# Perceiver block on one core: the order of the weight fills at the head, and three VectorE settings moved ahead of them

## The chip, the cores and the metric

The kernel runs on one core of a Trainium2 chip. The metric is the device time of one execution in microseconds (us); the median of three runs of the kernel before is 286.44 us (286.32 to 286.72).

## The reference, cut to what matters

One perceiver block in float32. Latents x (4 batches, 128 rows, 128 channels) read a context of 4 x 2048 rows through a mask, with 16 heads of 64; a local self-attention with 16 heads of 8 and a block of 8 experts follow. The change touches only what is prepared for the first attention:

```python
xn = layer_norm(x, g1, b1)
ln_lat = layer_norm(latents, g2, b2)
q = ln_lat @ Wq
kv = jnp.concatenate([xn, ln_lat], axis=1) @ Wkv
k, v = jnp.split(kv, 2, axis=-1)
...
weight = jnp.einsum('bhld,bhnd->bhln', q * scale, k * scale)
weight = jnp.where(full_mask[:, None, None, :], weight, neg)
weight = jax.nn.softmax(weight.astype(jnp.float32), axis=-1).astype(q.dtype)
out = jnp.einsum('bhln,bhnd->bhld', weight, v)
```

The mask lets through only the padding rows at the end of each context, so few of the 2048 rows of a batch are computed.

## The kernel before, in words

**No keys are computed.** The gain and the bias of the two layer norms are folded into the weights: a tile `gt` (128 x 2 x 128) holds diag(gain) with the bias as its last column, for the context (t=0) and for the latents (t=1). From it TensorE makes turned key weights (`wkT`), turned query weights (`wqT`) and value weights (`wv`). The product of query and key weights (`wqk`) is one 128x128 matrix for each head and t. `qq` = `wqk` times the turned, normalised latents (`zlT`) is then scored against the normalised context itself.

**A fill** is one such product: TensorE writes it into two of the eight PSUM banks, the pair being `e % 4` for fill number e, and raises `fill`. ScalarE copies it to f16 (the high part) and raises `hi` (line 1029, recorded at the helper's line 1019; for the last 16 fills line 1032, which adds the constant `level`). VectorE subtracts the high part from PSUM to get the low part and raises `lo` (`low(e)`, line 1324). All three engines take the fills in order of e; a pair of banks is free again when `lo` has reached e - 3.

There are 26 fills. Before: 0 and 1 the key weights (TensorE line 529, which waits for the two halves of the transfer of those weights), 2 the query weights (line 536), 3 the value weights of the context (line 519), 4 to 7 the weight products (line 560, 12 matmuls each), 8 the turned latents (line 571), 9 the value weights of the latents (line 519 again), 10 to 25 `qq` for each head (lines 549 to 551, six matmuls each). Fill 8 shares its banks with a small product (line 580) of `zlT` and `cw`, the last column of every `wqk`; it needs `cw`, which VectorE copies out of `wqk` after `low(7)` (line 1328).

**Around `low(7)`** VectorE copies `cw` (two copies), writes the constant `level` (512 on the last partition, 0 elsewhere; line 1331), and clears the last column of `wqk` (two clears, line 1333). The copies and clears raise `c_used` to 4, and TensorE waits for 4 ahead of line 580.

**Context statistics** (`context_moments(b)`, line 1345) of batch b stand in VectorE's queue after certain fills: batch 0 after fill 2, batch 1 after fill 7, batches 2 and 3 after fills 15 and 20. GpSimd waits for them and normalises the context rows (lines 352 to 388); when it is done with a batch, SyncE loads the next batch but one into the same half of the buffer `raw`.

**After the fills** come the maxima: for each batch TensorE scores all heads at the high parts (lines 634 and 648), VectorE reduces the scores to maxima (lines 1360 and 1405) in a table `mt`. Both tables are cleared (line 1390) between `low(25)` and the first reduction. Then follow the attention itself (lines 721 to 740 on TensorE; the scores once more through lines 549 to 551), the local attention, and the experts.

**SyncE's queue** at the head: mask, first half of the key weights (line 247), x (line 249), second half of the key weights, query weights (line 250), value weights (line 251), output weights.

Of the kernel before, what the change touches and what calls it, by code (L numbers as in the profile page):

```python
# [5 lines left out]
ALU = mybir.AluOpType  # L6
# [9 lines left out]
MASKED = -1e30  # L16
BARRED = -60000.0
LEVEL = 512.0
# [4 lines left out]
def perceiver_block(nc, x, ctxt, mask, gains, Wq, Wkv, Wout,  # L23
# [9 lines left out]
    HG = H // 2  # L33
# [14 lines left out]
    with ExitStack() as ctx:  # L48
# [3 lines left out]
        def sem(name):  # L52
# [127 lines left out]

        names = """mb_turned a_trh xp_done qk_split q_stacked k_stacked qk_fill v_fill v_hi v_lo bo_fill bo_done pads_done nb_done xb_done
            qk_32 mask_in x_in gb_in wk_in0 wk_in1 lat_scale wv_in wq_in wo_in late_in ctx_in0 ctx_in1
            const_done pool_fold fl_done cnt_done meta_done mb_done seq gt_done stat_ready rs_ready
            lat_ready fill hi lo c_done c_used ctx_rs z_ready zT_fill zT_copied slab_free q_scores q_max
            r_ready rT_done rT_copied row_set sc_ready exp_done p_ready pv_done t_hi t_lo u_done on_ready
            oT_fill oT_copied xo_done x1_done xT_fill xT_done ctx_bn z_full z_hi l_rows blank r_seq p_hi u_inv passed_dve
# [6 lines left out]
        ctx_rows = ctxt.rearrange("b (p c k) d -> b p k c d", p=NP, c=2)  # L193


        T_WK, T_WQ, T_WP, T_LT, T_QQ = 0, 2, 4, 8, 10
        T_WV = (3, 9)
        N_FILL = T_QQ + H

        WIDE = [slice(704 * k, 704 * k + 704) for k in range(3 * E * F // 704)]  # L200
# [20 lines left out]
        def prepared(e, part):  # L221

            src = ps[:, 2 * (e % 4):2 * (e % 4) + 2, :]
            flat = src.rearrange("p k n -> p (k n)")
            if e < T_WQ:
                return wkT[part][:, 1024 * e:1024 * e + 1024], flat
            if e == T_WQ:
                return wqT[:, part, :], flat
            if e in T_WV:
                return wv[:, part, T_WV.index(e), :, 0:DH], src.rearrange("p k (h d) -> p (k h) d", h=8)  # L230
            if e == T_LT:
                return zlT[:].rearrange("p a b l -> p (a b l)"), src[:, 0, :].bitcast(F16)
            if e < T_QQ:
                h = 4 * (e - T_WP)
                return (wqk[part][:, h:h + 4, :, :].rearrange("p (i k) t a -> p k i (t a)", k=2),
                        src.rearrange("p k (i n) -> p k i n", i=2))
            h = e - T_QQ
            return (qq[:, part, :, :, h * 128:h * 128 + 128],
                    src.rearrange("p t (b l) -> p t b l", b=B))
# [254 lines left out]
        def _(pe):  # L494
            def half(e, k):

                return ps[:, 2 * (e % 4) + k, :]
# [17 lines left out]
            def value_weights(t):  # L515

                e = T_WV[t]
                for k in range(2):
                    mm = pe.matmul(half(e, k), gt[:, t, :], wkv_s[:, INNER + k * 512:INNER + k * 512 + 512],
                                   start=True, stop=True)  # L520
                mm.then_inc(s["fill"], 1)

            blank(4)
            pe.wait_ge(s["gt_done"], 1)
            for p in range(HG):
                e = T_WK + p // 4
                if p % 4 == 0:
                    pe.wait_ge(s[f"wk_in{p // 4}"], 16)
                mm = pe.matmul(half(e, p // 2 % 2)[:, p % 2 * 256:p % 2 * 256 + 256],
                               wkv_s[:, p * 128:p * 128 + 128],  # L530
                               gt[:].rearrange("p t a -> p (t a)"), start=True, stop=True)
                if p % 4 == 3:
                    mm.then_inc(s["fill"], 1)
            pe.wait_ge(s["wq_in"], 16)
            for p in range(HG):
                mm = pe.matmul(half(T_WQ, p // 4)[:, p % 4 * 128:p % 4 * 128 + 128],
                               wq_s[:, p * 128:p * 128 + 128], gt[:, 1, :], start=True, stop=True)
            mm.then_inc(s["fill"], 1)

            pe.wait_ge(s["wv_in"], 16)  # L540

            pe.wait_ge(s["meta_done"], 1)
            pe.wait_ge(s["mb_done"], 1)
            value_weights(0)
            number, before, pairs, pairs_before = counts(pe)

            def three(dst, ah, al, bh, bl):
# [2 lines left out]
                pe.matmul(dst, ah, bl, start=False, stop=False)  # L550
                return pe.matmul(dst, al, bh, start=False, stop=True)  # L551

            for e in range(T_WP, T_LT):
                pe.wait_ge(s["lo"], max(T_WQ + 1, e - 3))
                for i in range(2):
                    p = 2 * (e - T_WP) + i
                    for k, m in ((0, 0), (0, 1), (1, 0)):
                        for r in range(2):
                            own = slice(64 * r, 64 * r + 64)
                            mm = pe.matmul(half(e, r)[:, i * 256:i * 256 + 256],  # L560
                                           wqT[own, k, p * 128:p * 128 + 128],
                                           wkT[m][own, p * 256:p * 256 + 256], start=k + m == 0, stop=k == 1,
                                           skip_group_check=True)
                mm.then_inc(s["fill"], 1)

            pe.wait_ge(s["lat_ready"], 1)
            pe.wait_ge(s["lo"], T_LT - 3)
            for hl in range(2):
# [5 lines left out]
            value_weights(1)  # L574

            pe.wait_ge(s["hi"], T_LT + 1)
            pe.wait_ge(s["c_used"], 4)
            for b in range(B):
                for k, m in ((0, 0), (0, 1), (1, 0)):
                    mm = pe.matmul(half(T_LT, 1)[:, 32 * b:32 * b + 32], zlT[:, k, b, :],  # L580
# [5 lines left out]
            for h in range(H):  # L586
                e = T_QQ + h

                pe.wait_ge(s["lo"], e - 3)
                for t in range(2):  # L590
                    mm = three(half(e, t), wqk[0][:, h, t, :], wqk[1][:, h, t, :], latT[0], latT[1])
                mm.then_inc(s["fill"], 1)
# [417 lines left out]
        def _(act):  # L1010
# [7 lines left out]
            def copy(o, i):  # L1018
                return act.activation(o, i, ACT.Copy)  # L1019
# [4 lines left out]
            for e in range(T_QQ):  # L1024
                act.wait_ge(s["fill"], e + 1)
                if e == T_WV[0]:

                    act.wait_ge(s["pool_fold"], 4)
                copy(*prepared(e, 0)).then_inc(s["hi"], 1)
            for e in range(T_QQ, N_FILL):  # L1030
                act.wait_ge(s["fill"], e + 1)
                act.activation(*prepared(e, 0), ACT.Identity, bias=level[:]).then_inc(s["hi"], 1)  # L1032
# [200 lines left out]
        def _(dve):  # L1233
# [81 lines left out]
            def low(e):  # L1315

                dve.wait_ge(s["hi"], e + 1)
                if e == T_LT:

                    dve.wait_ge(s["c_done"], 1)  # L1320
                    dve.tensor_copy(c32.rearrange("p b t h -> p (b t h)"), ps[:, 1, 0:32 * B]).then_inc(s["lo"], 1)
                    return
                o, i = prepared(e, 1)
                dve.tensor_tensor(o, i, prepared(e, 0)[0], ALU.subtract).then_inc(s["lo"], 1)  # L1324
                if e == T_LT - 1:
                    dve.wait_ge(s["lo"], e + 1)
                    for k in range(2):
                        dve.tensor_copy(cw[:, k, :, :], wqk[k][:, :, :, 127].rearrange("p h t -> p t h")
                                        ).then_inc(s["c_used"], 1)
                    dve.wait_ge(s["c_used"], 2)  # L1330
                    dve.tensor_scalar(level[:], ident[:, 127:128], LEVEL, None, ALU.mult)
                    for k in range(2):
                        dve.memset(wqk[k][:, :, :, 127], 0.0).then_inc(s["c_used"], 1)

# [13 lines left out]
                    ins.then_inc(s["ctx_bn"], 1)  # L1348


            after = {T_WQ: 0, T_LT - 1: 1, T_QQ + 5: 2, T_QQ + 10: 3}
            for e in range(N_FILL):
                low(e)
                if e in after:
# [31 lines left out]
                dve.scalar_tensor_tensor(out=rhl[:, 1, :, :], in0=r32[:], scalar=LEVEL + SHIFT / XSCALE, in1=rhl[:, 0, :, :],  # L1386
                                         op0=ALU.add, op1=ALU.subtract).then_inc(s["r_ready"], 1)

            for k in range(2):
                dve.memset(mt[k], 2 * MASKED).then_inc(s["r_seq"], 1)  # L1390
            dve.wait_ge(s["r_seq"], 2)
            for b in range(B):
                n, off = pairs(b), pairs_before(b)
# [273 lines left out]
```

## Time and profile before

| | |
|---|---|
| median of 3 runs | 286.44 us (286.32 to 286.72) |
| the profiled execution's own time | 287.09 us |
| its span | 285.0 us (2.09 us lie around it) |
| mean granted TensorE clock in it | 0.888 |
| TensorE busy | 242.8 us (85%) |
| VectorE busy | 213.2 us (75%) |
| ScalarE busy | 129.8 us (46%) |
| GpSimd busy | 123.3 us (43%) |

How to read it: the busy times are sums over stages with different limits, so no engine's share tells what a change at the head is worth. That is read from the chain of waits and from the order in time of the first 46 us. DVE is VectorE, ACT ScalarE, POOL GpSimd, PE TensorE, SP SyncE; a q behind a name is that engine's instruction queue.

### The profile page before, as it was taken

To read this page: it belongs to the slowest core of one execution; us is meant where nothing else is said; L and a number is where in the kernel's file an instruction comes from. 1 tells how busy PE (TensorE), PEld (TensorE's weight loads), DVE (VectorE), ACT (ScalarE), POOL (GpSimd) and SP (SyncE) were. 2 spreads that over 40 slices of the span, in tenths; PEclk is the share of its full clock that TensorE was granted. 3 is DMA by queue.
4 is the path that set the end of the run, shared out by engine and by line. 5 is a ranking of instruction groups with operands and counts; after the bars stand their busy time and mean duration, and the time that the engine had idled before them with its cause. 6 is when DMAs were issued, how large, how long until landed. Compare 5 with 4: busy or idle time off the path is not lost.

```text
span 285.0 us, 6886 instructions
## 1 busy us (share of the span) xinstructions
PE 242.8 (85%) x2127; PEld 132.8 (47%) x2127; DVE 213.2 (75%) x369; ACT 129.8 (46%) x210; POOL 123.3 (43%) x209
## 2 busy tenths in 40 slices
PE   6979995775878999999999999999888775499994
PEld 3644442442343245555445535355356654244553
DVE  5797999999979757666765655657576886569984
ACT  2586883002020564564545445554453557325540
POOL 3777387799400354433534355445600400104541
PEclk9999998555555899999999999999999999559998
DMA  5601108000000010000000000000000000000000
GB/s 159 212 3 37 37 0 305 2 1 2 0 5 0 2 43 10 3 1 2 0 0 0 0 0 2 0 0 2 0 1 3 5 2 2 0 0 2 0 3 37
DMA packets 5705, 6.31 MB, mean 22 GB/s; under 512 B 1584, under 2 KB 4784, under 8 KB 5552
## 3 DMA queue, kind: packets, MB, share of 16 engines
q1 hardware_dynamic: 5536, 5.98, 6.6%
q8 instruction: 15, 0.25, 0.4%
q14 instruction: 10, 0.08, 0.1%
q10 hardware_dynamic: 144, 0.00, 0.0%
HBM read 5.65 MB, written 0.26 MB: 21 GB/s over the span
## 4 chain that ended last, share of the span: by engine, by line
PE 40%; DVE 30%; issue 14%; POOL 6%; ACT 5%; DVEq 2%; DMA 2%; SPq 0%; POOLq 0%; ACTq 0%
DVE reg L1405 5%; PE ps L549 5%; PE ps L550 4%; PE ps L551 4%; POOL reg L438 4%; DVE qq L1324 4%; PE ps L648 4%; PE ps L695 3%; PE ps L737 3%; DVE reg L1434 3%; PE ps L739 3%; PE ps L738 3%; DVE reg L1440 2%; DVE zcT L1324 2%; PE ps L712 2%
## 5 line engine op out<-in xcount | busy, mean ns | idle before, releaser
L438 POOL CAST reg<-reg 128x512 f16<-128x512 f32 x64 | 50.0, 783 | 77.7 <-PE ps L739 54.1
L1434 DVE TENSOR_TENSOR reg<-reg 128x512 f16<-128x512 f32 x64 | 44.5, 706 | 34.7 <-POOL reg L438 34.7
L1072 ACT ACTIVATE reg<-ps,reg 128x512 f32<-128x512 f32 x48 | 31.5, 686 | 23.3 <-DVE reg L1434 17.7
L648 PE MATMUL ps<-zcT,qq 128*128 x96 | 24.2, 414 | 11.3 <-DVE reg L1405 6.2
L1405 DVE TENSOR_REDUCE reg<-ps 128x1024 f32 x24 | 28.3, 1218 | 2.8 <-PE ps L648 2.2
L1019 ACT ACTIVATE reg<-ps 128x512 f32<-128x512 f32 (+2 forms) x18 | 11.6, 665 | 40.0 <-PE ps L617 32.9
L1077 ACT ACTIVATE reg<-ps 128x1024 f16<-128x1024 f32 x16 | 16.4, 1024 | 17.6 <-PE ps L695 15.0
L1440 DVE SCALAR_TENSOR_TENSOR reg<-ps,reg 128x1024 f16<-128x1024 f32 x16 | 19.5, 1220 | 5.9 <-ACT reg L1077 5.9
L648 PEld LDWEIGHTS ps<-zcT,qq 128*128 128x128 f16 x96 | 10.9, 133 | 23.5 <-DVE reg L1405 12.6
L1019 ACT ACTIVATE qq<-ps 32x144 f32<-32x144 f32 (+7 forms) x38 | 15.2, 418 | 14.4 <-PE ps L787 3.7
L737 PE MATMUL ps<-reg,zc 128*128 128x512 f16 x48 | 18.3, 381 | 2.6 <-DVE reg L1434 2.4
L1032 ACT ACTIVATE qq<-ps,level 128x1024 f16<-128x1024 f32 x16 | 17.8, 1114 | 4.9 <-PE ps L551 4.9
L489 POOL TENSOR_TENSOR zc<-zc 128x512 f16<-128x512 f32 x10 | 11.6, 1160 | 19.0 <-ACT zc L1019 19.0
L1324 DVE TENSOR_TENSOR qq<-ps,qq 128x1024 f16<-128x1024 f32 x16 | 18.9, 1221 | 1.2 <-ACT qq L1032 0.9
L443 POOL TENSOR_TENSOR rsl<-rsl,neghalf 128x3 f32<-128x3 f32 (+1 forms) x4 | 2.8, 710 | 38.2 <-DVE rsl L1261 38.2
L549 PE MATMUL ps<-qq,zcT 128*128 128x512 f16 (+1 forms) x48 | 18.2, 379 | 0.1
L738 PE MATMUL ps<-reg,zc 128*128 128x512 f16 x48 | 18.2, 379 | 0.0
L739 PE MATMUL ps<-reg,zc 128*128 128x512 f16 x48 | 18.2, 379 | 0.0
L551 PE MATMUL ps<-qq,zcT 128*128 128x512 f16 (+1 forms) x48 | 18.2, 379 | 0.0
L550 PE MATMUL ps<-qq,zcT 128*128 128x512 f16 (+1 forms) x48 | 18.2, 379 | 0.0
L1072 ACT ACTIVATE reg<-ps 128x512 f32<-128x512 f32 x16 | 9.6, 597 | 12.8 <-DVE reg L1434 8.2
L695 PEld LDWEIGHTS ps<-wv,reg 128*128 128x128 f16 x384 | 12.4, 97 | 4.6 <-issue 2.1
(250 smaller groups left out, 539.8 us busy)
## 6 DMA issues: line engine op xcount, KB each, us to landing
reg<-in_L_ffn_w SPq DMA_DIRECT2D x1, 2112.0 KB, 9.0
raw<-in_ctx SPq DMA_DIRECT2D x6, 128.0 KB, 2.1
reg<-in_L_xattn_Wkv SPq DMA_DIRECT2D x2, 256.0 KB, 4.8
reg<-in_L_xattn_Wq SPq DMA_DIRECT2D x1, 512.0 KB, 6.1
reg<-in_L_xattn_Wkv SPq DMA_DIRECT2D x1, 512.0 KB, 6.9
wo_s<-in_L_xattn_Wout SPq DMA_DIRECT2D x1, 512.0 KB, 8.1
xs<-in_x SPq DMA_DIRECT2D x1, 256.0 KB, 5.0
qq<-reg SPq DMA_DIRECT2D x16, 4.0 KB, 1.8
```

Of the source, the lines that this page charges most:

```text
L438: pool.tensor_copy(ph[:, k, :], p32[:, k, :]).then_inc(s["p_hi"], 1)
L549: pe.matmul(dst, ah, bh, start=True, stop=False)
L550: pe.matmul(dst, ah, bl, start=False, stop=False)
L551: return pe.matmul(dst, al, bh, start=False, stop=True)
L648: mm = pe.matmul(bank[:, m * 256:m * 256 + 256], query(4 * k + 2 * j + m, 0), keys, start=m == 0, stop=m == 1, skip_group_check=True)
L737: pe.matmul(d, z[0], ph[:, k, :], start=alone, stop=False, skip_group_check=True)
L738: pe.matmul(d, z[0], pl[:, k, :], start=False, stop=False, skip_group_check=True)
L1019: return act.activation(o, i, ACT.Copy)
L1072: act.activation(p32[:, k, :], ps[:, k, :], ACT.Exp, bias=bias, scale=XSCALE).then_inc(s["exp_done"], 1)
L1324: dve.tensor_tensor(o, i, prepared(e, 0)[0], ALU.subtract).then_inc(s["lo"], 1)
L1405: dve.tensor_reduce(mt[b % 2][:, bass.ds(i + 2, 1), 4 * k:4 * k + 4].rearrange("p o h -> p (o h)"), ps[:, w:w + 2, :].rearrange("p k (h n) ...
L1434: dve.tensor_tensor(pl[:, k, :], p32[:, k, :], ph[:, k, :], ALU.subtract).then_inc(s["p_ready"], 1)
```

## The change

It renumbers the fills and moves three settings.

- The query weights become fill 1 and the second key weights fill 2. TensorE so waits for the query weights' transfer first.
- The weight products become fills 3 to 6, the value weights of the context fill 7. The turned latents stay fill 8, the latents' value weights fill 9, `qq` fills 10 to 25.
- The first two weight products wait for `lo` of 2, the last two for 3. Value weights (fill 7) wait for `lo` of 4.
- `cw` is copied and `wqk` cleared after `low(6)`. Line 580 waits for the two copies alone; the first `qq` waits for the clears.
- `level` and both clears of the maxima's table are written ahead of `low(0)`; ScalarE waits for a new semaphore `level_set` ahead of fill 10.
- The statistics of batch 1 move from behind `low(7)` to behind `low(9)`.

```diff
-        T_WK, T_WQ, T_WP, T_LT, T_QQ = 0, 2, 4, 8, 10
-        T_WV = (3, 9)
+        T_WK, T_WQ, T_WP, T_LT, T_QQ = (0, 2), 1, 3, 8, 10
+        T_WV = (7, 9)
...
-            for p in range(HG):
-                e = T_WK + p // 4
-                if p % 4 == 0:
-                    pe.wait_ge(s[f"wk_in{p // 4}"], 16)
-                mm = pe.matmul(half(e, p // 2 % 2)[:, p % 2 * 256:p % 2 * 256 + 256],
...
+            def key_weights(k):
+
+                pe.wait_ge(s[f"wk_in{k}"], 16)
+                for p in range(4):
+                    c = (4 * k + p) * 128
+                    mm = pe.matmul(half(T_WK[k], p // 2)[:, p % 2 * 256:p % 2 * 256 + 256], wkv_s[:, c:c + 128],
+                                   gt[:].rearrange("p t a -> p (t a)"), start=True, stop=True)
+                mm.then_inc(s["fill"], 1)
+
+            key_weights(0)
             pe.wait_ge(s["wq_in"], 16)
...
-
-            pe.wait_ge(s["wv_in"], 16)
+            key_weights(1)
 
             pe.wait_ge(s["meta_done"], 1)
             pe.wait_ge(s["mb_done"], 1)
-            value_weights(0)
             number, before, pairs, pairs_before = counts(pe)
...
-            for e in range(T_WP, T_LT):
-                pe.wait_ge(s["lo"], max(T_WQ + 1, e - 3))
+            for e in range(T_WP, T_WP + 4):
+
+                pe.wait_ge(s["lo"], T_WK[(e - T_WP) // 2] + 1 if e >= T_WP + 2 else T_WQ + 1)
...
+            pe.wait_ge(s["wv_in"], 16)
+            pe.wait_ge(s["lo"], T_WV[0] - 3)
+            value_weights(0)
             pe.wait_ge(s["lat_ready"], 1)
...
-            pe.wait_ge(s["c_used"], 4)
+            pe.wait_ge(s["c_used"], 2)
...
                 pe.wait_ge(s["lo"], e - 3)
+                if h == 0:
+                    pe.wait_ge(s["c_used"], 4)
...
+            act.wait_ge(s["level_set"], 1)
             for e in range(T_QQ, N_FILL):
...
-                if e == T_LT - 1:
+                if e == T_WP + 3:
                     dve.wait_ge(s["lo"], e + 1)
...
                     dve.wait_ge(s["c_used"], 2)
-                    dve.tensor_scalar(level[:], ident[:, 127:128], LEVEL, None, ALU.mult)
...
-            after = {T_WQ: 0, T_LT - 1: 1, T_QQ + 5: 2, T_QQ + 10: 3}
+            dve.tensor_scalar(level[:], ident[:, 127:128], LEVEL, None, ALU.mult).then_inc(s["level_set"], 1)
+            for k in range(2):
+                dve.memset(mt[k], 2 * MASKED).then_inc(s["r_seq"], 1)
+            after = {T_WK[1]: 0, T_WV[1]: 1, T_QQ + 5: 2, T_QQ + 10: 3}
...
-            for k in range(2):
-                dve.memset(mt[k], 2 * MASKED).then_inc(s["r_seq"], 1)
             dve.wait_ge(s["r_seq"], 2)
```

The tile of destination of each fill is chosen by its new number in the same way (two hunks of `prepared`, not shown).

## Rows read from the trace of the kernel before

**Rows 1.** The page: its first line.
```profile
span 285.0 us, 6886 instructions
```

**Rows 2.** Chain of waits, head and maxima's start: start us, us, what.
```profile
10.40 2.36 DVE reg L1324 x2
...
15.93 4.63 DVE zcT L1324 x4
20.58 0.61 DVE cw L1328 x2
...
22.26 0.23 PE ps L549
...
39.62 5.77 DVE qq L1324 x5
45.40 0.36 DVE reg L1390 x2
...
46.04 1.24 DVE reg L1360
```

**Rows 3.** Timeline of TensorE, head: start us, us, line, operation, count, idle before it.
```profile
6.22 3.62 PE L529 MATMUL ps<-gt,reg 128*128 128x256 f32 x16
...
9.68 1.95 PE L536 MATMUL ps<-gt,reg 128*128 128x128 f32 x16
...
14.00 2.79 PE L560 MATMUL ps<-reg,zcT 64*128 64x256 f16 x48 [0.66 <-DVE zcT L1324]
...
17.30 0.61 PE L571 MATMUL ps<-identh,zl 128*128 128x128 f16 x8 [0.50 <-DVE zcT L1324]
...
18.34 1.99 PE L519 MATMUL ps<-reg,gt 128*128 128x512 f32 x4 [0.43 <-DVE zcT L1324]
...
21.81 0.45 PE L580 MATMUL ps<-cw,zlT 128*128 128x32 f16 x12 [1.49 <-DVE zcT L1333]
```

**Rows 4.** Timeline of ScalarE, head.
```profile
11.66 1.02 ACT L1019 ACTIVATE zcT<-ps 128x1024 f16<-128x1024 f32 x1 [0.76 <-PE ps L536]
...
14.87 3.77 ACT L1019 ACTIVATE reg<-ps 128x1024 f16<-128x1024 f32 x4 [0.46 <-PE ps L560]
...
24.90 1.11 ACT L1032 ACTIVATE qq<-ps,level 128x1024 f16<-128x1024 f32 x1 [0.18 <-PE ps L551]
```

**Rows 5.** Timeline of VectorE, head.
```profile
13.87 0.49 DVE L1345 BATCH_NORM_STATS2 st<-raw  x2
...
21.21 0.15 DVE L1331 TENSOR_SCALAR level<-ident 128x1 f32<-128x1 f32 x1
...
22.67 1.22 DVE L1324 TENSOR_TENSOR wv<-ps,wv 128x1024 f16<-128x1024 f32 x1
...
24.75 1.23 DVE L1324 TENSOR_TENSOR qq<-ps,qq 128x1024 f16<-128x1024 f32 x1 [0.86 <-ACT qq L1032]
...
38.84 0.86 DVE L1345 BATCH_NORM_STATS2 st<-raw  x4
```

**Rows 6.** Issue of the query weights on SyncE's queue, and the DMA issues' median time to landing.
```profile
2.76 0.43 SPq L250 DMA_DIRECT2D reg<-in_L_xattn_Wq  x1
...
reg<-in_L_xattn_Wq SPq DMA_DIRECT2D x1, 512.0 KB, 6.1
```

**Rows 7.** Timeline of GpSimd: the last step of batch 1.
```profile
28.49 0.67 POOL L388 TENSOR_TENSOR zc<-raw,zc  x1 [0.18 <-POOL zc L386]
```

**Rows 8.** Busy time by stretch: us, PE, PEld, DVE, ACT, POOL (instructions), granted clock, DMA share, GB/s.
```profile
94.00:95.00 1.00, 1.00 (x4) 0.42 (x3) 0.81 (x3) 0.23 (x1) 0.00 (x0) 0.53 0.03 4
...
254.00:256.00 2.00, 2.00 (x9) 0.61 (x8) 1.83 (x9) 0.00 (x0) 0.00 (x0) 0.66 0.00 0
```

**Rows 9.** Chain of waits at the attention's first scores and at the experts' first products.
```profile
94.66 0.42 PE ps L549
95.08 0.22 PE ps L550
...
252.28 0.43 PE ps L550
```

More of the change, by code:

```diff
@@ L182, in perceiver_block @@
             qk_32 mask_in x_in gb_in wk_in0 wk_in1 lat_scale wv_in wq_in wo_in late_in ctx_in0 ctx_in1
-            const_done pool_fold fl_done cnt_done meta_done mb_done seq gt_done stat_ready rs_ready
+            level_set const_done pool_fold fl_done cnt_done meta_done mb_done seq gt_done stat_ready rs_ready
             lat_ready fill hi lo c_done c_used ctx_rs z_ready zT_fill zT_copied slab_free q_scores q_max
@@ L224, in prepared @@
             flat = src.rearrange("p k n -> p (k n)")
-            if e < T_WQ:
-                return wkT[part][:, 1024 * e:1024 * e + 1024], flat
+            if e in T_WK:
+                c = 1024 * T_WK.index(e)
+                return wkT[part][:, c:c + 1024], flat
             if e == T_WQ:
@@ L232, in prepared @@
                 return zlT[:].rearrange("p a b l -> p (a b l)"), src[:, 0, :].bitcast(F16)
-            if e < T_QQ:
+            if e < T_WP + 4:
                 h = 4 * (e - T_WP)
@@ L524, in _ @@
             pe.wait_ge(s["gt_done"], 1)
-            for p in range(HG):
-                e = T_WK + p // 4
-                if p % 4 == 0:
-                    pe.wait_ge(s[f"wk_in{p // 4}"], 16)
-                mm = pe.matmul(half(e, p // 2 % 2)[:, p % 2 * 256:p % 2 * 256 + 256],
[L530 to L533, printed above, removed]
+            def key_weights(k):
[6 more added lines that the diff above has]
+            key_weights(0)
             pe.wait_ge(s["wq_in"], 16)
```

## The prediction

> **What bounds the kernel now.** I read the page first for the span, 285.0 us [rows 1]; the execution itself took 287.09 us, so 2.09 us lie around the span. Then I read the chain of waits over the first 60 us, since the change touches only what happens there. It shows four stretches [rows 2]. From 10.40 us VectorE is the chain: seven low parts at 1.16 to 1.20 us each with a short break, up to the copies of `cw` at 20.58. Then TensorE waits for the clears, the small product passes, and from 22.26 us TensorE is the chain for the first six `qq` fills. After that VectorE is it again: five low parts in 5.77 us from 39.62 on end at 45.39. Last come the two table clears at 45.40 and the first reduction at 46.04. The timeline of TensorE shows the same from the other side: 1.49 us idle ahead of line 580, 0.43 to 0.66 us ahead of three earlier steps [rows 3]. ScalarE was never late except behind TensorE [rows 4]. VectorE was idle 0.86 us once, ahead of the first `qq` low part at 24.75 [rows 5].
>
> So a head that reaches the first `qq` matmul sooner is worth what it saves, as long as VectorE can follow, and whatever is taken off VectorE between 45.39 and 46.04 is worth itself.
>
> **Fills 0 to 2.** The query weights were issued at 2.76 us and took 6.1 us to land: 8.86 us [rows 6]. TensorE is done with the first key half at 6.22 + 3.62 / 2 = 8.03 us [rows 3], so it now stands idle for 0.83 us. I start line 536 at 9.1 us: 0.24 us for the semaphore and a first weight load that no matmul hides. From its first matmul to its eviction on ScalarE went 11.66 - 9.68 = 1.98 us [rows 3, 4], so `hi(1)` is 11.08 to 12.10 us. Second key half: half of 3.62 us behind it, so `hi(2)` is 12.89 to 13.91.
>
> VectorE writes `level` (0.15 us [rows 5]) and clears two tables (0.36 us [rows 2]) ahead of `low(0)`, which so runs 10.88 to 12.06 us instead of from 10.40. I cost these 0.5 us at nothing: `low(1)` could not start before 12.10 anyway, because of the query weights. If that cover were gone, they would cost up to 0.5 us. `low(1)` ends at 13.3, `low(2)` waits for 13.91 and ends at 15.1 us, the statistics of batch 0 (0.49 us [rows 5]) at 15.7. Before, the same two steps ended at 14.4: the low part left out in between (fill 3, value weights, 1.2 us) pays for this lateness.
>
> **Fills 3 to 6.** The first weight product needs `lo` of 2, at 13.3 us; from its first matmul to its eviction 14.87 - 14.00 = 0.87 us [rows 3, 4]. So ScalarE makes `hi(3)` by 15.3, ahead of VectorE at 15.7, and four evictions in 3.77 us [rows 4] stay ahead. The four low parts take 4.63 us [rows 2]: 15.7 to 20.3 us, where before they ended at 20.56. `cw` is copied by 20.9.
>
> **To the first `qq` matmul.** This is now TensorE's chain. `low(3)` ends at 16.85; value weights 1.9 to 1.99, turned latents 0.61, value weights of the latents 1.9 to 1.99 us [rows 3], all back to back, since `lo` of 5 and 6 come at 18.0 and 19.2. That ends at 21.4 us. `cw` is there, `zlT` is evicted, and line 580 starts at 21.41 instead of 21.81 [rows 3]: **0.40 us gained**. The wait for the clears (1.49 us idle) is gone because they run beside the value weights. Bounds: 0.2 us if every fill's handover costs 0.05 us more; 0.7 if the weight load is ready at landing and each value fill takes 1.88.
>
> The new TensorE gap at 8.0 to 8.9 us could also touch its clock. The rows show that 1.49 us idle ahead of line 580 [rows 3] was followed by `qq` matmuls at their fast 0.22 us [rows 2], so the clock stood at its upper level, 2.4 GHz; I therefore cost the gap at nothing. The Trainium skill speaks against that in its general form ("TensorE: Matmul & The Clock Gate", What's actually happening): throttled is the default and only recent activity keeps the full rate. By that rule alone, were the gap enough, the two f32 fills behind it would take twice as long, some 3.5 us more, and the sum would be near 288.
>
> **VectorE behind it.** Evictions of `qq` come 0.40 us earlier, so `low(10)` could start at 24.35 us. Ahead of it now stand the clears, `low(7)` (to 22.2), the copy of fill 8, `low(9)` and the statistics of batch 1. `hi(9)` ends at about 22.5, so `low(9)` at 23.72 (1.22 us [rows 5]), the statistics at 24.27. It fits by 0.1 us; the idle 0.86 us of before is used up. Should it be 0.2 us late, it is made good within two fills: a low part takes 1.16 us (5.77 / 5) against the 1.29 us of six matmuls. At `low(15)` the lead of 0.40 us stands again and passes through both VectorE stretches.
>
> What is late next: GpSimd begins batch 1 about 1.1 us later, as its statistics moved behind `low(9)`; its last step at 28.49 us [rows 7] goes to some 29.6. SyncE then loads batch 3, whose statistics are not touched before 38.84 us [rows 5]. Over 5 us of slack, cost nothing. The transfer of the experts' weights waits for the last fill and comes 0.40 us sooner.
>
> **The clears at 45.40.** From the end of `low(25)` to the first reduction went 46.04 - 45.40 = 0.64 us [rows 2]: 0.36 us of clears and 0.28 us in which the queue waited for them and then worked out its registers. With the clears done long ago the registers are ready before `low(25)` ends, and some 0.06 us are left. **0.58 us gained**; at least the 0.36 us, at most 0.64. The scores for that reduction need `lo` of 24 and come 0.40 us earlier too, far ahead.
>
> **Sum:** 0.40 + 0.58 = 0.98 us. Against the profiled execution's own time that is 287.09 - 0.98 = 286.11 us. The median shown is 286.44, 0.65 below the profiled one, so I take the difference there: 286.44 - 0.98 = 285.46, **285.5 us**.
>
> **The rivals.** About 0.2% (0.57 us) is what a measurement of this kernel can tell from no change.
>
> *A: the gain passes whole* (0.50). Behind 46 us everything waits on data, not on a time; range 0.6 to 1.35 us gained, 285.1 to 285.85.
>
> *B: the granted clock takes half back* (0.25). The clock rises at about 94.94 us (0.53 in the stretch 94 to 95) and again at about 255.36 (0.66 in 254 to 256) [rows 8]. In both places TensorE is the chain: matmuls cost 0.42 to 0.43 us before the rise and 0.22 after it [rows 9]. If the rises stay where they are while the work comes earlier, more work is done at the slow rate. At the first, the last two scores matmuls of six fall back: 0.4 us lost, 0.6 left. At the second, work 0.6 us earlier loses 0.3. Left are 0.3 us: 286.15 us, no change that can be told. For it: both rises lie inside dense work. Against it: nothing ties them to the start of the span, and three runs lie within 0.40 us. The Trainium skill (same page and section) holds that the activity window runs freely and doesn't start with the kernel; by that the rises would wander from run to run and A would hold in the mean.
>
> *C: TensorE's chain at the head brings nothing* (0.12). The query weights are the weak point: every 0.1 us later than 8.86 goes into `hi(1)`, `hi(2)`, `low(2)` and all behind. They had landed by 9.68 at the latest, when line 536 ran [rows 3]; landing only then costs 0.6 us, so the head would lose 0.2 and the clears alone bring 0.58: 286.05 us. Against it: the landing is a row of its own [rows 6].
>
> *D: slower* (0.07). The rise at 255.36 comes later by more than the work comes earlier. There the chain is matmuls at 0.43 against 0.22 us [rows 8, 9], so each us of delay costs half a us. From 2.0 us of delay on the gain is gone; 4 us make 2.0 - 0.98 = 1.0 us slower, 287.45 us. The clock lost in the new gap at 8.0 us (one in a hundred) is counted here.
>
> *E: better than the sum* (0.06). A rise comes earlier by a few us instead: up to 1 us more, near 284.6.
>
> **How the numbers follow.** Faster by over 0.57 us: all of A, E, and a little of C: 0.58. Within 0.57 us: B, the most of C, a share of D: 0.36. Slower: 0.06. The time is A's, 285.5 us. The range takes in A whole, B and C: 284.7 to 286.4 us, which leaves out most of D and half of E.
>
> **What would show it.** In the changed kernel: line 536 starts near 9.1 us with some 0.8 us idle ahead of it; `low(1)` follows `low(0)` almost at once; `cw` is copied near 20.3; the idle ahead of line 580 is gone and it starts near 21.4; the first `qq` low part near 24.35; the first reduction near 45.05, 1.0 us earlier than 46.04. The two rises of the clock against 94.94 and 255.36 tell A from B. Wrong would be: line 536 starting after 9.5 us, a VectorE idle stretch over 0.5 us between `low(1)` and `low(6)` other than the wait for `hi(2)`, or a first reduction 1 us early with a span that is not shorter.

## The result, and the profile after

The changed kernel takes 284.27 us (median of 6 runs, 282.65 to 284.83) against 286.51 us of the kernel before (6 runs, 285.96 to 286.72): ratio 0.9922, 95% interval 0.9894 to 0.995. It is 2.2 us faster; 0.98 us and a range down to 284.7 us were predicted. The profiled execution took 284.83 us, its span 282.9 us against 285.0 [rows 1]. One run of the kernel before, at 290.4 us, fell into the chip's slower state and is left out of every figure below.

The timeline of TensorE at the head (start us, us, engine, line, operation, count, idle before it) answers to [rows 3]. Line numbers have moved: 532 and 539 are the key and query weights, 562 the weight products, 520 the value weights, 576 the turned latents, 585 the small product.

```profile
6.25 3.15 PE L532 MATMUL ps<-gt,reg 128*128 128x256 f32 x8
9.23 1.95 PE L539 MATMUL ps<-gt,reg 128*128 128x128 f32 x16
11.02 1.89 PE L532 MATMUL ps<-gt,reg 128*128 128x256 f32 x8
13.55 1.48 PE L562 MATMUL ps<-reg,zcT 64*128 64x256 f16 x24 [0.65 <-DVE zcT L1332]
15.29 1.48 PE L562 MATMUL ps<-reg,zcT 64*128 64x256 f16 x24 [0.25 <-DVE reg L1332]
16.89 1.96 PE L520 MATMUL ps<-reg,gt 128*128 128x512 f32 x4
18.68 0.61 PE L576 MATMUL ps<-identh,zl 128*128 128x128 f16 x8
19.13 1.94 PE L520 MATMUL ps<-reg,gt 128*128 128x512 f32 x4
20.90 0.46 PE L585 MATMUL ps<-cw,zlT 128*128 128x32 f16 x12
```

The 1.49 us of idle ahead of the small product are gone and it starts at 20.90 us, not 21.81: 0.91 us. Two things are to be seen. The value weights start at 16.89, where 16.85 was predicted, yet the product starts 0.5 us sooner than predicted: the starts 16.89, 18.68, 19.13, 20.90 lie 1.79, 0.45 and 1.77 us apart, while the printed lengths are 1.96, 0.61 and 1.94. And the first fill took 3.15 us for 8 matmuls, where [rows 3] has 3.62 us for 16: the clock was still at its lower level for most of that fill, so TensorE was busy until the query weights had landed and the idle stretch of 0.8 us that was predicted ahead of line 539 isn't there. Nothing behind it is late.

VectorE's timeline of the same stretch:

```profile
10.43 0.15 DVE L1358 TENSOR_SCALAR level<-ident 128x1 f32<-128x1 f32 x1 [2.03 <-issue]
10.57 0.37 DVE L1360 MEMSET reg<- 128x160 f32 x2
10.85 1.16 DVE L1332 TENSOR_TENSOR reg<-ps,reg 128x1024 f16<-128x1024 f32 x1
12.27 1.22 DVE L1332 TENSOR_TENSOR zcT<-ps,zcT 128x1024 f16<-128x1024 f32 x1 [0.26 <-ACT zcT L1026]
14.00 1.23 DVE L1332 TENSOR_TENSOR reg<-ps,reg 128x1024 f16<-128x1024 f32 x1 [0.51 <-ACT reg L1026]
```

The three settings run from 10.43 to 10.85 us and cost nothing: `low(1)` still waits 0.26 us for the query weights. At the other end the tables are ready when they are needed:

```profile
40.99 3.50 DVE L1332 TENSOR_TENSOR qq<-ps,qq 128x1024 f16<-128x1024 f32 x3
44.41 2.34 DVE L1370 TENSOR_REDUCE reg<-ps 128x8 f32<-128x1024 f32 x2
46.68 2.55 DVE L1413 TENSOR_REDUCE reg<-ps 128x1024 f32 x2
```

The first reduction starts at 44.41 instead of 46.04 us [rows 2], 1.63 us sooner: 0.91 of the head and 0.72 of the clears. The rest of the span in steps (start of the same instruction in the two profiles, before and after; a pair reduction is VectorE's reduction of one step of scores, lines 1405 and 1413):

| | before | after | lead |
|---|---|---|---|
| small product ahead of `qq` | 21.81 | 20.90 | 0.91 |
| first reduction of the maxima | 46.04 | 44.41 | 1.63 |
| last pair reduction | 93.17 | 89.86 | 3.31 |
| last sum into x | 281.87 | 279.76 | 2.11 |

So the maxima gave 1.7 us that I hadn't predicted, and the stages behind them took 1.2 us back in this profile. The stretches of the changed kernel (us, PE, PEld, DVE, ACT, POOL with instructions, granted clock, DMA share, GB/s) show why the latter:

```profile
90.00:91.00 1.00, 1.00 (x4) 0.33 (x4) 1.00 (x1) 0.25 (x1) 0.00 (x0) 0.65 0.00 0
...
234.00:235.00 1.00, 0.32 (x4) 0.03 (x2) 0.55 (x2) 0.96 (x3) 0.00 (x0) 0.53 0.00 0
235.00:254.00 19.00, 13.75 (x133) 7.79 (x133) 11.45 (x39) 6.35 (x20) 1.42 (x2) 0.50 0.01 2
254.00:256.00 2.00, 2.00 (x9) 0.57 (x8) 0.97 (x2) 0.56 (x2) 0.00 (x0) 0.87 0.00 0
```

At the attention the rise moved along with the work: it came near 90.7 us, not 94.94. But the clock was at half from 234.1 us on, where the kernel before had it high until about 241.7, and the rise near 254.5 hardly moved while the work had come 3.0 us forward. That is rival B's mechanism at the second place, in this one execution.

### The profile page after: what moved, and what is told of

It reads as the page before. It is cut to its first block, busy times and chain, and to the rows that moved or that the text cites. A ratio compares the mean times of both kernels' runs of the same rounds, so it can differ in the third digit from the quotient of the medians.

```text
span 282.9 us, 6889 instructions
## 1 busy us (share of the span) xinstructions
PE 244.0 (86%) x2127; PEld 133.6 (47%) x2127; DVE 211.3 (75%) x369; ACT 129.8 (46%) x210; POOL 123.0 (43%) x209
## 4 chain that ended last, share of the span: by engine, by line
PE 46%; DVE 25%; issue 14%; POOL 5%; ACT 5%; DVEq 2%; POOLq 0%; ACTq 0%
DVE reg L1413 5%; PE ps L655 5%; PE ps L550 5%; PE ps L552 4%; PE ps L551 4%; POOL reg L439 4%; PE ps L702 3%; DVE qq L1332 3%; DVE reg L1442 3%; PE ps L744 3%; PE ps L746 3%; PE ps L745 3%; DVE reg L1448 2%; PE ps L719 2%; PE ps L532 2%
## 5 line engine op out<-in xcount | busy, mean ns | idle before, releaser
L655 PE MATMUL ps<-zcT,qq 128*128 x96 | 23.0, 397 | 10.1 <-DVE reg L1413 5.3
```

Of the source, the lines that this page charges most:

```text
L655: mm = pe.matmul(bank[:, m * 256:m * 256 + 256], query(4 * k + 2 * j + m, 0), keys, start=m == 0, stop=m == 1, skip_group_check=True)
```

## The experiments

Each was timed beside fresh runs of the kernel before, whose medians were 286.93, 286.58, 286.86 and 287.08 us in the four groups, with single runs from 284.7 to 288.2. The three runs at hand for the prediction, 0.4 us apart, had shown too little of that scatter.

### First group: the parts alone, and both kernels again

**a_settings** is the kernel before with the settings moved (`level_set` as in the change):

```diff
-                    dve.tensor_scalar(level[:], ident[:, 127:128], LEVEL, None, ALU.mult)
...
+            dve.tensor_scalar(level[:], ident[:, 127:128], LEVEL, None, ALU.mult).then_inc(s["level_set"], 1)
+            for k in range(2):
+                dve.memset(mt[k], 2 * MASKED).then_inc(s["r_seq"], 1)
             after = {T_WQ: 0, T_LT - 1: 1, T_QQ + 5: 2, T_QQ + 10: 3}
...
-            for k in range(2):
-                dve.memset(mt[k], 2 * MASKED).then_inc(s["r_seq"], 1)
             dve.wait_ge(s["r_seq"], 2)
```

> The kernel before with only the constant level and the two table clears moved ahead of low(0). Theory 1 (the gain is made at the head: 0.9 us by the order of the fills, 0.7 us by the clears; what is more is the clock): the first reduction of line 1360 starts at 45.3 to 45.4 us if the head hides the three settings, the median falls by 0.6 to 0.8 us. In this order low(1) has no query weights to wait for, so the settings could cost up to 0.5 us at the head: then first reduction at 45.8 and a fall of 0.2. Theory 2 (the change mainly moves the places where the clock rises and falls): no tie to 0.7 us, and the spread of the runs exceeds the difference.

Measured: 285.68 us, ratio 0.9966 (0.9941 to 0.9991). In its profile the last low part (two in 2.37 us from 43.86) runs straight into the first reduction at 46.15 us: the 0.65 us gap is gone. The head's own marks in this profile are late (product at 22.65 us) because its first fills ran at half rate, as seen below; from the product to the first reduction go 23.50 us, against 24.23 in the kernel before, so the settings are worth 0.73.

**b_fills** is the rest: the changed kernel with `level` back beside the `cw` copies and the clears back ahead of the reductions (the diff above, turned round).

> The changed kernel with the clears back ahead of the reductions and level back behind the cw copies; only the order of the fills and the places of waits and statistics changed. Theory 1: the line 580 product starts near 20.9 us, as in the changed kernel, first reduction near 45.1 us, median 0.9 us (0.7 to 1.2) below before. Theory 2: the first reduction is the same, but the time scatters by 1 us and more with the mean granted clock and its median says little.

Measured: 284.98 us, ratio 0.996 (0.9929 to 0.9991). Its clears stand at 44.27 and the first reduction at 44.94, against 46.04: about 1.1 us from the order of the fills alone, and the 0.67 us gap is there again. The ratios of the two parts, 0.34% and 0.40%, add up to the change's 0.78% within their intervals.

**c_before_again** and **d_after_again** are the two kernels unchanged.

> The kernel before, unchanged. Theory 1: ratio 1.00, each run within 0.4 us. Theory 2: the runs scatter with the mean granted clock, about 0.6 us for each 0.01 of it as in the six runs of the changed kernel (284.83 at 0.890, 282.65 at 0.915), and the profile shows the rises and falls elsewhere than at 47.16, 94.94, 241.72 and 255.37 us.

> The changed kernel, unchanged. Theory 1: 1.6 us below before plus what the clock gives, head marks as in its first profile (first reduction at 44.4 to 44.5 us). Theory 2: the profile shows the clock's rises and falls elsewhere, the head marks the same, and the end differs from 282.9 us by what the clock does between 46 us and the end.

Measured: 286.42 us (284.67 to 288.21), ratio 0.999 (0.9958 to 1.0022); and 283.85 us (283.31 to 284.63), ratio 0.9914 (0.9878 to 0.9949). The expected 0.4 us for single runs of the kernel before was wrong; they go with the mean granted clock (284.67 us at 0.915, 288.21 at 0.885). The second profile of the changed kernel has the same head (product at 20.87, first reduction at 44.38 us). The second one of the kernel before is earlier at both marks (21.57 and 45.80), so the lead is 0.70 us at the product and 1.42 at the first reduction. The difference to the first profile is one copy of `cw`: 0.50 us there, ending at 21.08 beside a GpSimd instruction that ends at 21.04; 0.25 us here, and 0.20 in the changed kernel.

### Second group: which fill matters, and what shortened the maxima

**e_keys_first** is the changed kernel with the query weights third again:

```diff
-        T_WK, T_WQ, T_WP, T_LT, T_QQ = (0, 2), 1, 3, 8, 10
+        T_WK, T_WQ, T_WP, T_LT, T_QQ = (0, 1), 2, 3, 8, 10
...
             key_weights(0)
+            key_weights(1)
             pe.wait_ge(s["wq_in"], 16)
...
-                pe.wait_ge(s["lo"], T_WK[(e - T_WP) // 2] + 1 if e >= T_WP + 2 else T_WQ + 1)
+                pe.wait_ge(s["lo"], T_WQ + 1)
```

> The changed kernel with the query weights as fill 2 again, behind both key halves; the weight products so wait for lo of 3; value weights stay fill 7 and the settings at the head. Theory 1a (the query weights as fill 1 matter, since the weight products start a fill earlier): first product of line 580 at 21.6 to 21.8 us instead of 20.9, first reduction at 45.2 to 45.5, median 0.6 to 0.9 above the changed kernel's. Theory 1b (only the value weights' place matters): marks and median as in the changed kernel, within 0.2 us, or earlier, as TensorE does not wait for a transfer.

Measured: 285.43 us, ratio 0.9967 (0.9937 to 0.9998); the product of line 580 starts at 21.80 us, 0.9 us behind the changed kernel. Its TensorE timeline shows the wait that the early query weights shorten (the first line is the two key fills):

```profile
6.29 4.05 PE L532 MATMUL ps<-gt,reg 128*128 128x256 f32 x16
10.18 1.95 PE L540 MATMUL ps<-gt,reg 128*128 128x128 f32 x16
14.50 2.79 PE L562 MATMUL ps<-reg,zcT 64*128 64x256 f16 x48 [2.37 <-DVE zcT L1332]
```

TensorE stands 2.37 us until the third low part is made, against 0.65 and 0.25 us in the changed kernel. So theory 1a holds in its direction: the query weights' place pays. Its size is mixed with the clock. The key fills took 4.05 us here, 0.43 more than the 3.62 of [rows 3] at the full rate, and the weight products start 4.32 us behind line 540, as they do behind line 536 in [rows 3]; so of the 0.95 us between the weight products' starts (14.50 and 13.55) about 0.5 is the query weights' place and 0.4 the half rate, an estimate from these rows. Nor is the value weights' place worth nothing: from the first weight product to the product of `cw` go 7.30 us here, against 7.81 and 7.55 in the first two profiles of the kernel before (0.25 of the 7.81 is the long copy of `cw`), so it and line 580's earlier release brought 0.2 to 0.3 us with that copy taken out.

**f_hold_before** and **g_hold_after** are the kernel before and the changed one with GpSimd's splitting of the experts' weights held back:

```diff
             pool.wait_ge(s["w_in"], 16)
+            stack_picks()
+            pool.wait_ge(s["r_ready"], 2)
             for k, part in enumerate(WIDE):
+                if k == 5:
+                    pool.wait_ge(s["r_ready"], 3)
...
-            stack_picks()
```

> The kernel before with GpSimd's splitting of the experts' weights (lines 416 and 418) held until VectorE has made the second batch's shifts, the last sixth until the third's, and the pick tables made ahead of it. Theory 3 (VectorE's short shift instructions, 0.15 to 0.2 us each when alone, wait behind GpSimd's 0.8 to 1.5 us ones, and how much depends on how the two streams fall against each other): the second batch's shifts take 1.1 us instead of 4.3, the maxima get 2.5 to 3.2 us shorter, the median falls by 2.3 to 3 us. Theory 2 (the clock makes the differences inside the maxima): the shifts stay as long, no change.

> The same hold in the changed kernel. Theory 3: it falls by 2 to 2.5 us against the changed kernel, to some 281.7, and lies 1.3 to 1.9 us below f_hold_before, the head's gain alone, since the contention that made the rest is gone in both. If instead the difference to f_hold_before stays at 2.5 us, what lies beyond the head's 1.6 us has another cause. Theory 2: no change against the changed kernel.

Measured: 285.15 us, ratio 0.9957 (0.9929 to 0.9985); and 282.69 us (281.43 to 284.04), ratio 0.9868 (0.984 to 0.9897). The timeline of VectorE and GpSimd in the kernel before, at the second batch's shifts, shows the cause. (Shifts are what VectorE makes of a batch's maxima, in a chain of six small instructions, each waiting for the one before.)

```profile
64.94 1.51 POOL L418 TENSOR_TENSOR raw<-reg,raw 128x704 f16<-128x704 f32 x1
65.25 1.26 DVE L1374 TENSOR_TENSOR both<-reg 128x32 f32<-128x32 f32 x1
66.40 0.77 POOL L416 CAST reg<-reg 128x704 f16<-128x704 f32 x1
66.48 0.17 DVE L1375 MEMSET reg<- 128x128 f32 x1
66.57 0.63 DVE L1377 TENSOR_TENSOR mall<-both 128x16 f32<-128x16 f32 x1
67.24 0.19 DVE L1379 TENSOR_TENSOR r<-reg,mall 128x32 f32<-128x32 f32 x1
67.25 1.55 POOL L418 TENSOR_TENSOR reg<-reg 128x704 f16<-128x704 f32 x1
67.53 1.32 DVE L1384 TENSOR_SCALAR rhl<-r 128x32 f16<-128x32 f32 x1
68.75 0.77 POOL L416 CAST reg<-reg 128x704 f16<-128x704 f32 x1
68.88 0.69 DVE L1386 SCALAR_TENSOR_TENSOR rhl<-r,rhl 128x32 f16<-128x32 f32 x1
```

and in g_hold_after:

```profile
62.31 0.18 DVE L1386 TENSOR_TENSOR both<-reg 128x32 f32<-128x32 f32 x1
62.47 0.17 DVE L1387 MEMSET reg<- 128x128 f32 x1
62.55 0.15 DVE L1389 TENSOR_TENSOR mall<-both 128x16 f32<-128x16 f32 x1
62.73 0.19 DVE L1391 TENSOR_TENSOR r<-reg,mall 128x32 f32<-128x32 f32 x1
63.03 0.18 DVE L1396 TENSOR_SCALAR rhl<-r 128x32 f16<-128x32 f32 x1
63.24 0.19 DVE L1398 SCALAR_TENSOR_TENSOR rhl<-r,rhl 128x32 f16<-128x32 f32 x1
63.58 0.78 POOL L431 CAST raw<-reg 128x704 f16<-128x704 f32 x1 [4.10 <-DVE rhl L1398]
```

Six small instructions take 1.12 us alone and 4.32 us beside GpSimd. Each one held up ends within 0.1 us of the end of a GpSimd instruction (66.51 and 66.45, 67.20 and 67.17, 68.85 and 68.80). With the unchanged splitting these shifts took 4.32, 4.72 and 2.89 us in the three profiles of the kernel before (the third is n_before_look) and 3.46, 3.62 and 3.80 in the three of the changed one, so their length differs by run and the change doesn't steadily shorten them. From first reduction to last pair reduction go 47.13 us before, 45.45 after, 45.07 with the hold before, 44.48 with the hold after. At the medians the hold brought 1.4 us before and 1.2 to 1.6 us after, less than expected. g_hold_after beats both kernels.

The expectation had also said what a difference of 2.5 us between the two would mean, and that is what came: 285.15 - 282.69 = 2.46 us with the contention gone from both. So what lies beyond the head's gain has another cause as well. In the two profiles the lead is 1.80 us at the first reduction, 2.13 at the first pair reduction and 2.39 at the last. The 0.33 us of the first pair is the clock: it fell at 47.0 us in the one and 47.2 in the other, but the changed order had the first pair's matmuls done by then. The remaining 0.26 us stays open.

**h_keep** is the changed kernel with matmuls that compute nothing in a free bank:

```diff
+                def keep(times):
+                    for _ in range(times):
+                        pe.matmul(ps[:, 2, :], identh[:], latT[0], start=True, stop=True)
...
                         mm.then_inc(s["q_scores"], 1)
+                        keep(2)
...
                 turn_pairs(b)
+                if first:
+                    pe.wait_ge(s["lo"], N_FILL)
+                keep(6)
```

> The changed kernel with matmuls that compute nothing into the free bank 2 during the maxima: six ahead of each batch's pairs, two behind each step of four. Theory 2: the clock stays at 2.4 GHz between 46 and 92 us, the reductions keep their pace of 1.2 us (VectorE sets it), and the waits of 1.0 us for four matmuls at the start of each batch halve: maxima 1 to 2 us shorter, attention starts at the full clock (0.5 us more), and the scatter of the runs shrinks. If the clock falls nevertheless, the added matmuls cost 0.85 us a step at 1.2 GHz and the maxima get several us longer.

Measured: 283.52 us (282.46 to 286.41), ratio 0.9905 (0.9866 to 0.9944): no gain over the changed kernel that can be told. The stretches say where it went:

```profile
44.00:90.00 46.00, 38.93 (x253) 20.43 (x250) 43.80 (x55) 6.37 (x24) 26.58 (x45) 1.00 0.11 43
90.00:216.00 126.00, 117.97 (x1020) 63.44 (x1020) 81.55 (x139) 64.98 (x99) 52.66 (x71) 1.00 0.02 4
216.00:226.00 10.00, 7.43 (x215) 5.99 (x213) 8.28 (x16) 5.37 (x11) 3.32 (x4) 0.90 0.01 2
```

The clock did stay at full all through the maxima, which took 43.8 us instead of 45.5. But it fell in the local attention instead, at 224.1 us and again at 237.7, where d_after_again holds it until 238.4; the stages behind the maxima took 190.35 us against 188.74. The scatter of the runs did not shrink. Whether the later falls follow from the earlier full rate or came by chance stays open, but a short fall at that place needs no added matmuls: f_hold_before has one at 224.5 us and j_stats one at 223.7, and the stages behind the maxima took 190.06 and 189.66 us there.

### Third group: both edits, the statistics, and a shift of GpSimd

**i_hold_keep** joins g_hold_after and h_keep; **j_stats** is the changed kernel with `T_WP + 3: 1` in place of `T_WV[1]: 1`; **k_shift** is the kernel before with

```diff
             pool.wait_ge(s["w_in"], 16)
+            link(pool.memset(reg[:, 6100:6612].bitcast(F16), 0.0))
```

> The changed kernel with both the hold of GpSimd's splitting and the added matmuls in the maxima. If the two causes are separate (contention 1.2 us by g_hold_after, clock in the maxima 1.5 us at the marks of h_keep), the maxima last 42.8 to 43.3 us instead of 45.5 and the median is 281.0 to 282.0, faster than both kernels and than either edit. If h_keep's shorter maxima came from another fall of the two streams, no more than g_hold_after's 282.7.

> The changed kernel with the statistics of batch 1 back right behind the cw copies and clears (after low(6)). Predicted as costing nothing either way: the first product of line 580 as in the changed kernel (20.9 to 21.3 us), GpSimd begins batch 1 some 2 us earlier; low(7) to low(10) later by 0.5 us, made good before low(15). Median within 0.3 us of the changed kernel's 283.9 to 284.3. A rival: since GpSimd's stream then falls elsewhere against VectorE's, the second batch's shifts change in length and the median with them by up to 1 us; but GpSimd is next gated by batch 2's statistics, so I expect the same 3.5 us of shifts.

> The kernel before with one GpSimd memset of 0.9 us that nothing needs, ahead of the splitting of the experts' weights, and nothing else. Theory 3: the splitting falls 0.9 us later against VectorE's shifts of the second batch, as it does 0.7 us later against them in the changed kernel; their length changes from 4.3 us (4.7 in the second profile) to 3.4 to 3.9, the maxima get shorter by 0.5 to 1.0 us though work was only added, the median falls by as much. Against it: shifts stay at 4.3 to 4.7 us and the maxima at 47.1 to 47.2.

Measured: i_hold_keep 283.46 us, ratio 0.9868 (0.9834 to 0.9902), not the 281.0 to 282.0 expected. Its maxima last 42.56 us, the shortest of all, but the stages behind them again 190.4, and its product starts only at 22.15 us, since the key weights landed later and the clock rose later. It doesn't beat g_hold_after's 282.69; their ratios are the same.

j_stats 284.48 us, ratio 0.9922 (0.9895 to 0.9949), product at 20.92 us. The median is within what was expected, but the first reduction starts at 44.90 us, 0.49 later than in the changed kernel: the delay was not made good. With the statistics ahead of it `low(7)` is late, and the second `qq` fill, which needs that pair of banks, waits:

```profile
22.98 0.39 PE L550 MATMUL ps<-zlT,reg 128*128 128x512 f16 x1 [0.30 <-DVE wv L1332]
```

In the changed kernel this matmul starts at 22.50 us. So moving the statistics behind `low(9)` was a needed part of the change.

k_shift 287.14 us, ratio 1.0013 (0.9986 to 1.004): in its profile the second batch's shifts are down to 3.77 us, as theory 3 has it, but the median didn't follow. With n_before_look's 2.89 us in the unchanged kernel this says that how the two streams fall against each other differs by run, and that the 1 us of the maxima in the first pair of profiles is not a steady gain of the change.

### Fourth group: the clock's first rise

**l_cold_before** and **m_cold_after** have seven of the eight warming matmuls at the start removed, which compute nothing:

```diff
-            blank(4)
+            blank(1)
...
-            blank(4)
             pe.wait_ge(s["gt_done"], 1)
```

**n_before_look** and **o_after_look** are the unchanged kernels.

> The kernel before with one of its eight warming matmuls at the start left in and seven gone (they compute nothing), so that the clock rises later than 8 us. Theory 4 (the old order's head hangs on the clock's first rise: all of its fp32 fills stand one behind the other on TensorE, and VectorE's low part of the value weights is on the path; the new order waits for the query weights' landing anyway, which hides a slow first fill): first product of line 580 at 23.5 to 25 us instead of 21.5 to 21.8, median 2 to 3 us above the kernel before. Rival: the rise costs both orders the same.

> The changed kernel with the same seven warming matmuls gone. Theory 4: first product of line 580 at 21.5 to 23 us, and the median 2.8 to 3.8 us below l_cold_before, more than the 2.2 us of the pair with the warming matmuls. Rival: 2.2 us or less below it, as far above the changed kernel as l_cold_before is above the kernel before.

> The kernel before once more, for one more pair of first rise and head. Theory 4: line 580 starts at 21.5 to 21.8 us if the clock rises at 6.2, at 22.5 to 23.3 if it rises at 8.7 or later. Rival: no relation.

> The changed kernel once more. Theory 4: line 580 starts at 20.4 to 21.2 us wherever up to 8.9 us the clock rises. Rival: later by as much as the kernel before is.

Measured: l_cold_before 289.14 us (286.37 to 289.92), ratio 1.0072 (1.0044 to 1.0101); m_cold_after 284.62 us (283.71 to 284.96), ratio 0.9921 (0.9892 to 0.995). At the medians the two orders now lie 4.5 us apart, not 2.2: the old one lost 2.1 us, the new one 0.3 to 0.8. The profiles below don't bear this out at the head. n_before_look (one run, 286.10 us) shows a late rise in the unchanged kernel, here the timeline of its TensorE:

```profile
6.23 4.65 PE L529 MATMUL ps<-gt,reg 128*128 128x256 f32 x16
10.71 1.95 PE L536 MATMUL ps<-gt,reg 128*128 128x128 f32 x16
...
22.54 0.45 PE L580 MATMUL ps<-cw,zlT 128*128 128x32 f16 x12 [1.18 <-ACT wv L1019]
```

The first fills take 4.65 us instead of 3.62 [rows 3], since their first matmuls ran at half rate, and the product starts at 22.54, 0.73 us later than in [rows 3]. o_after_look (283.47 us) starts it at 20.77. In the profiles of the two unchanged kernels and of the cold pair (the trace's record of the granted clock begins with its first rise, and the time of that is given beside each product):

| first fills | product, order before (rise) | product, changed (rise) |
|---|---|---|
| at full rate, or soon | 21.81 (6.2), 21.57 (6.2) | 20.87 (6.2), 20.77 (6.9) |
| half rate at first | 22.54 (8.2) | 20.90 (8.8) |
| warming removed | 23.20 (9.2) | 22.08 (10.6) |

The lead is 0.7 to 1.0 us where the first fill ran fast and 1.6 us where it didn't. The edited kernels fit in: a_settings has 22.65 with a rise at 8.4 in the old order, j_stats 20.92 with one at 8.7 in the new. The new order hides a slow first fill only as long as the query weights are still on their way. With the rise at 10.6 and 10.8 us its product comes at 22.08 (m_cold_after) and 22.15 us (i_hold_keep), 1.2 us and more late. In the cold pair's profiles the old order lost 1.4 to 1.6 us at the product and the new one 1.2 to 1.3, of which some 0.3 is the key weights' landing, later in m_cold_after than in l_cold_before; that is nearer to the rival's "the same for both" than to theory 4.

In these profiles a late head didn't make the old kernel's whole run longer either. Its profiles with an early product have 47.13 and 47.21 us from the first reduction to the last pair reduction, those with a late one 45.30 (n_before_look) and 45.28 (l_cold_before), mostly since the shifts of the second batch took 2.89 and 3.11 us instead of 4.32 and 4.72. Their profiled executions took 286.10 and 286.37 us, against 287.09 and 286.88. What separates the medians of the cold pair stays open: of l_cold_before's 12 runs eight took 288.6 to 289.9 us and four 286.4 to 287.8, and the profiled one was the quickest of all.

## Why the prediction was wrong in size

- **The direction and the places were right**: TensorE's stall ahead of line 580 gone, settings free at the head, VectorE able to follow, the statistics and the weights' transfer harmless, the clears worth their gap.
- **The step that failed first is "To the first `qq` matmul": 0.40 us gained.** It measured 0.91 in the profile pair, and 0.70 in the second pair. 0.5 us of it is an error of reading: I added the printed lengths of three groups of matmuls, each of which overlaps its successor by about 0.17 us; the starts lie 4.01 us apart where I counted 4.56. The 21.81 that I compared with held a `cw` copy drawn out by 0.25 us.
- **The same step left out a condition.** It was costed against one profile in which the clock had risen by the time of the first fill. The old order has its first fp32 fills in one chain on TensorE with VectorE right behind; the new one waits for a transfer that lands near 8.9 us anyway, so a slow first fill hides under it up to then. With half rate at first the lead was 1.6 us (n_before_look against the changed kernel's first profile). That this lead reaches the end isn't shown: that execution of the kernel before was shorter than the two with a fast first fill, not longer.
- **The gap on TensorE's clock** was rightly costed at nothing: in d_after_again TensorE stood idle 0.76 us ahead of line 539, and the eight matmuls of the second key fill behind it took 1.89 us, the full rate. The sum that the prediction gives for the rival rule is off by one: 285.5 + 3.5 is 289, not 288.
- **The slack on VectorE** was misjudged: "made good within two fills" is contradicted by j_stats, where 0.5 us ahead of `low(7)` were still missing at the first reduction. As placed in the change the statistics cost nothing.
- **"The clears at 45.40": 0.58 us** measured 0.72; the whole gap went, with no 0.06 us left.
- **The step that put the time outside the range is "the gain passes whole": behind 46 us the maxima were put at nothing.** The head's sum of 0.98 us was 1.63 at the first reduction, which taken from 286.44 gives 284.8, still inside. But the lead grew to 3.31 us by the last pair reduction (3.15 with the second profiles, 2.35 with the third, 2.39 with the hold in both kernels). 0.3 us of it came at the first pair reduction, whose matmuls ran before the clock fell (0.61 us for four, against 1.03). The rest of the first pair's growth is mostly VectorE behind GpSimd, which differs by run and of which the third pair has nothing; at the medians 2.46 us remain with it taken out, of which the profiles give 2.39.
- **Rival B** had half a point in one profile: at the experts the rise stayed near 254.5 us while the work moved, and 1.2 us were given back there and in the local attention. In d_after_again and o_after_look it came at 252.0 and 252.7 us, with the work, and the stages behind the maxima took 188.7 and 188.9 us, as in the kernel before (188.7). At the attention the rise moved along each time. The Trainium skill's rule ("TensorE: Matmul & The Clock Gate", What's actually happening) is that the activity window runs freely and doesn't reset when a kernel starts. The traces agree as far as they go: the first rise came at 6.2, 6.2 and 8.2 us in three executions of the kernel before and at 8.8, 6.2 and 6.9 in three of the changed one. The kernel before took 284.67 to 288.21 us in 92 runs, those at a mean clock of 0.909 and more at most 285.53, those at 0.885 and less at least 286.35; three runs within 0.40 us had misled me to weigh this as small, and my range had no room for it.

## What to carry to other kernels

Add start-to-start intervals of matmul groups, not their printed lengths: the tail of one lies under the next. When a step's price hangs on TensorE's clock, cost it at both rates; an order that waits for a transfer anyway hides a slow start until the transfer lands, one that chains all its fills doesn't. Don't take a head's lead for the whole run's: follow it to the last stage in more than one pair of profiles, since here it grew and shrank by 1 to 2 us on the way. Look for idle windows of one elementwise engine before letting the other run long instructions: holding GpSimd's work until the short serial chain on VectorE was over was worth 1.2 to 1.6 us here.

## What the runs showed of the hardware that I had not expected

VectorE instructions of 0.15 to 0.19 us took 0.6 to 1.3 us while GpSimd ran casts and subtractions of 704 columns, and ended with them; two instructions of 0.17 and 0.19 us between them were not held. The same kernel's runs spread over 3.5 us, by and large with the mean granted clock. The stretch view gives the clock as 1.00 at the very head although matmuls there ran at half rate: the length of a matmul (0.77 against 0.38 us for the same form in l_cold_before), not that column, tells it:

```profile
L528 PE MATMUL ps<-gt,reg x16: 379/380/767, 6.3 to 11.0; 128*128 128x256 f32 x16
```
